# Another static order of all steps of a 16-batch decoder layer

### Which function is being tuned?

```python
def bit_linear(x, w):
    x_scale = clip(max(abs(x), axis=-1), 1e-05, None)
    x_q = clip(round(x / x_scale * 127), -128, 127)
    w_c = w - mean(w); w_scale = clip(mean(abs(w_c)), 1e-05, None)
    w_q = clip(round(w_c / w_scale), -1, 1)
    return einsum('bsi,oi->bso', x_q, w_q) * (w_scale * x_scale / 127)

# block 1: gated linear recurrence, then a gated network
h = rms_norm(x, g_pre)
a = sigmoid(bit_linear(h, w_a) + decay_bias)
i = sigmoid(bit_linear(h, w_i)); v = bit_linear(h, w_v)
rec = scan(a, sqrt(1 - a * a) * (i * v))          # along the tokens
ffn = bit_linear(silu(bit_linear(rms_norm(rec, g_post), w_gate)), w_down)
x = layernorm(x + (x + rec + ffn))
# block 2: cross-attention, 16 heads of 16 channels, rotary positions
Q = rope(x @ Wq.T + bq); K = rope(ctx @ Wk.T + bk); V = ctx @ Wv.T + bv
x = layernorm(x + softmax(Q K.T / 4, masked) V @ Wo.T + bo)
# block 3: three layers with weights of +1 and -1, 256(x,-x) -> 1024 -> 1024 -> 256
h = s0 * (concat(x, -x) @ W0); h = relu(h) * 2
h = s1 * (h @ W1); h = relu(h) * 2
x = layernorm(x + s2 * (h @ W2))
```

### What does the change do?

All entries of TIMES, BEGIN and PACE get other numbers, so every engine's queue and the rings' slot assignment may be in another order, in all stages and batches. The instructions are the same. The new tables come from an order search whose cost of a small GpSimd operation has the time that it waits for the running VectorE operation. In batch 0, by the tables: the ScalarE step of kT stood at 40.4, ahead of rqT (43.2) and gate0 (46.5), and now stands at 51.0, behind rqT (44.2), gate0 (48.3) and gate1 (48.8). GpSimd's w:wq stood behind cn and cg and now stands ahead of w:wk, w:sq and stat2.

```diff
 TIMES = {
     "weights": """
-        w:s V-302.832 P-10.472 | w:m V-82.877 A-38.813 P0.144 | w:a V-79.589 | w:iv V10.845
-        w:g1 A-27.715 P5.285 | w:g2 V-46.123 A16.04 P15.948 | w:gate V23.006 | w:down G26.652
-        w:bv P24.641 A25.749 | w:bias P27.626 V33.797 | w:h0 P35.393 | w:h1 P81.876 | w:h2 P30.079
-        w:h3 P77.817 | w:h4 P24.945 | w:h5 P33.385 | w:h6 P88.972 | w:h7 P32.752 | w:h8 P88.613
-        w:h9 P32.711 | w:h10 P86.165 | w:h11 P31.158 | w:h12 P41.458 | w:h13 P75.561 | w:h14 P68.144
-        w:h15 P89.694 | w:h16 P81.542 | w:h17 P32.548 | w:h18 P31.224 | w:h19 P55.069 | w:h20 P85.072
-        w:h21 P43.801 | w:h22 P61.135 | w:h23 P40.074 | w:h24 P46.056 | w:h25 P36.397 | w:h26 P37.827
-        w:h27 P40.077 | w:h28 P83.335 | w:h29 P47.006 | w:h30 P47.844 | w:h31 P52.831
-        w:mask V28.943 S29.384 P31.924 | w:sgn V13.952 | w:k0 V43.95 | w:k2 V26.037 | w:k1.0 A33.478
-        w:k1.1 A37.336 | w:k1.2 A38.562 | w:k1.3 A63.517 | w:rope G12.447 P14.638 A18.332
-        w:bqk P19.19 A20.407 | w:sq A17.184 P25.262 V28.738 G32.36 | w:bs G33.2 A60.694 | w:tab V33.378
+        w:s V-214.91 P-25.64 | w:m V-142.672 A-108.945 P-14.864 | w:a V-47.327 | w:iv V4.268
+        w:g1 A-106.106 P-12.344 | w:g2 V-47.06 A7.933 P-11.612 | w:gate V20.038 | w:down G23.264
+        w:bv P25.973 A27.412 | w:bias P26.991 V28.402 | w:h0 P38.298 | w:h1 P47.95 | w:h2 P68.222
+        w:h3 P92.333 | w:h4 P25.022 | w:h5 P34.526 | w:h6 P70.367 | w:h7 P30.043 | w:h8 P79.104
+        w:h9 P47.477 | w:h10 P81.073 | w:h11 P47.866 | w:h12 P35.691 | w:h13 P81.239 | w:h14 P47.81
+        w:h15 P87.705 | w:h16 P49.505 | w:h17 P33.952 | w:h18 P77.058 | w:h19 P44.654 | w:h20 P78.472
+        w:h21 P30.866 | w:h22 P29.837 | w:h23 P35.786 | w:h24 P41.233 | w:h25 P42.457 | w:h26 P40.327
+        w:h27 P37.003 | w:h28 P54.313 | w:h29 P30.122 | w:h30 P28.388 | w:h31 P84.718
+        w:mask V30.3 S26.895 P30.279 | w:sgn V8.031 | w:k0 V45.897 | w:k2 V35.525 | w:k1.0 A31.579
+        w:k1.1 A36.456 | w:k1.2 A39.341 | w:k1.3 A68.346 | w:rope G4.747 P5.045 A19.954
+        w:bqk P18.727 A22.835 | w:sq A18.667 P23.735 V29.438 G33.95 | w:bs G36.664 A38.898
+        w:tab V39.385 | w:wk G33.021 | w:wq G28.888""",
     "recurrent": """
-        loadx S35.247 | scale A6.193 G-5.503 V-2.838 | stat1 G12.554 | round V13.012
-        xqT P15.769 A18.905 | iv0 P20.613 A21.454 V22.273 | iv1 P23.79 A26.541 V25.9 | a P19.291 A20.294
-        aT P23.121 A25.636 | sq A27.56 | ivT P26.901 V30.633 | cum V31.5 | recur V32.056
-        rec P33.818 A35.922 V33.395 | max2 V35.64 | stat2 G33.576 | round2 V36.667 | rqT P37.964 A41.876
-        gate0 P40.701 A45.094 V46.973 | gate1 P42.062 A45.277 V47.217 | stat3 G50.494 | round3 V48.125
-        sqT P51.168 A53.428 | down P55.03 V56.844 | bn V58.314 G68.593 | x1 V65.581""",
+        loadx S39.393 | scale A1.099 G-1.539 V-2.464 | stat1 G12.978 | round V13.27 | xqT P15.911 A18.44
+        iv0 P20.096 A22.47 V22.404 | iv1 P24.356 A26.995 V26.344 | a P18.485 A20.278
+        aT P22.558 A25.292 | sq A27.344 | ivT P27.486 V29.704 | cum V30.793 | recur V31.299
+        rec P33.404 A36.433 V33.237 | max2 V34.191 | stat2 G35.209 | round2 V37.728 | rqT P39.216 A41.67
+        gate0 P41.965 A45.704 V46.856 | gate1 P42.829 A46.145 V47.591 | stat3 G56.268 | round3 V47.983
+        sqT P51.369 A53.478 | down P55.148 V55.912 | bn V58.458 G64.862 | x1 V64.153""",
     "keys": """
-        loadc S39.178 | kT P37.434 A40.219 | v P53.051 A54.66 | rotk G47.474 | kp A49.731 G58.291
-        kput S18.55 | kget S34.488""",
+        loadc S45.111 | kT P37.153 A41.434 | v P51.935 A54.684 | rotk G49.904 | kp A50.276 G54.417
+        kput S27.658 | kget S38.101""",
     "context": """
-        cn A16.553 P19.326 V21.848 G29.535 | cg G31.775""",
+        cn A18.864 P20.877 V22.023 G39.915 | cg G43.135""",
...
 BEGIN = {
     "weights": [0],
-    "recurrent": [1.192, 52.876, 93.297, 138.874, 186.585, 233.962, 281.99, 329.381,
-                  377.05, 423.519, 470.538, 518.898, 567.272, 613.821, 662.745, 709.477],
-    "keys": [1.594, 27.9, 99.905, 145.213, 194.7, 239.491, 289.558, 337.401,
-             382.149, 428.583, 476.772, 526.474, 573.633, 622.236, 669.999, 717.958],
...
+    "recurrent": [1.914, 52.9, 94.106, 139.545, 187.359, 235.631, 283.663, 331.608,
+                  378.557, 425.364, 473.479, 522.124, 569.775, 617.181, 665.614, 712.437],
+    "keys": [10.943, 28.131, 101.35, 149.355, 195.116, 242.429, 292.133, 339.75,
+             386.31, 433.582, 481.898, 529.124, 577.322, 623.244, 672.063, 721.412],
...
 PACE = {
     "weights": [1],
-    "recurrent": [1.004, 1, 1.001, 1.013, 1, 1, 1, 1, 1, 1, 1, 1, 1, 1.004, 0.983, 1.03],
-    "keys": [0.73, 0.923, 0.979, 1.02, 1, 1, 1, 1, 1, 1, 1, 1, 1, 0.949, 0.908, 1.08],
-    "context": [0.398, 0.546, 0.464, 0.525, 1, 1, 1, 1, 1, 1, 1, 1, 1, 0.928, 0.91, 1.238],
...
+    "recurrent": [1.015, 1.014, 1.001, 1.013, 1, 1, 1, 1, 1, 1, 1, 1, 1, 0.998, 0.984, 1.03],
+    "keys": [0.79, 0.968, 0.993, 0.826, 1, 1, 1, 1, 1, 1, 1, 1, 1, 1.174, 1.005, 1.106],
+    "context": [0.63, 0.275, 0.466, 0.826, 1, 1, 1, 1, 1, 1, 1, 1, 1, 0.2, 0.907, 0.932],
...
```

More of the change, by code:

```diff
@@ L81 @@
-        w:wk G33.638 | w:wq G42.38""",
-    "recurrent": """
-        loadx S35.247 | scale A6.193 G-5.503 V-2.838 | stat1 G12.554 | round V13.012
-        xqT P15.769 A18.905 | iv0 P20.613 A21.454 V22.273 | iv1 P23.79 A26.541 V25.9 | a P19.291 A20.294
-        aT P23.121 A25.636 | sq A27.56 | ivT P26.901 V30.633 | cum V31.5 | recur V32.056
-        rec P33.818 A35.922 V33.395 | max2 V35.64 | stat2 G33.576 | round2 V36.667 | rqT P37.964 A41.876
-        gate0 P40.701 A45.094 V46.973 | gate1 P42.062 A45.277 V47.217 | stat3 G50.494 | round3 V48.125
-        sqT P51.168 A53.428 | down P55.03 V56.844 | bn V58.314 G68.593 | x1 V65.581""",
+        w:s V-214.91 P-25.64 | w:m V-142.672 A-108.945 P-14.864 | w:a V-47.327 | w:iv V4.268
@@ L89 @@
     "keys": """
-        loadc S39.178 | kT P37.434 A40.219 | v P53.051 A54.66 | rotk G47.474 | kp A49.731 G58.291
-        kput S18.55 | kget S34.488""",
+        loadc S45.111 | kT P37.153 A41.434 | v P51.935 A54.684 | rotk G49.904 | kp A50.276 G54.417
+        kput S27.658 | kget S38.101""",
     "context": """
-        cn A16.553 P19.326 V21.848 G29.535 | cg G31.775""",
+        cn A18.864 P20.877 V22.023 G39.915 | cg G43.135""",
     "queries": """
-        x1T P63.889 A66.442 | xb G90.868 | q P68.183 A68.734 | rotq G73.169 V70.323 | qa V71.594
@@ L96 @@
-        qp A76.099 V74.882 | qput S44.983 | qget S51.584""",
+        x1T P64.156 A66.245 | xb G98.992 | q P68.324 A70.448 | rotq G71.805 V71.441 | qa V71.967
+        qp A75.131 V74.052 | qput S45.574 | qget S49.01""",
     "scores": """
-        score0 P88.33 V90.541 | score1 P90.299 V91.079 | score2 P90.72 V94.359 | score3 P92.926 V97.378
-        score4 P98.128 V100.433 | score5 P98.719 V100.508 | score6 P104.055 V106.054
-        score7 P104.082 V109.473 | max P112.282 A115.368 V115.2 | maxrow S84.953""",
+        score0 P88.674 V92.349 | score1 P91.876 V92.421 | score2 P92.159 V94.413
@@ L101 @@
+        score3 P93.906 V98.036 | score4 P99.273 V100.904 | score5 P99.446 V102.019
+        score6 P104.221 V106.132 | score7 P104.665 V109.315 | max P113.561 A116.09 V115.968
+        maxrow S86.605""",
     "values": """
-        exp0.0 P117.598 A119.694 | exp0.1 P117.721 A120.404 | pv0 P121.231 | exp1.0 P119.969 A122.536
-        exp1.1 P120.16 A123.473 | pv1 P123.098 A127.866 | exp2.0 P121.867 A124.041
-        exp2.1 P121.94 A125.572 | pv2 P123.971 | exp3.0 P123.1 A125.759 | exp3.1 P123.835 A125.799
@@ L105 @@
-        pv3 P128.309 A132.961 | oTok P129.648 V134.899 | oT P134.434 A137.271 | wo P139.007 V140.586
-        bn2 V140.628 G146.459 | x2 V145.088""",
-    "network": """
[L108 to L115, removed]
+        exp0.0 P116.142 A118.544 | exp0.1 P116.218 A118.716 | pv0 P119.976 | exp1.0 P119.679 A121.72
@@ new lines @@
+        exp1.1 P120.288 A121.921 | pv1 P124.195 A128.11 | exp2.0 P120.686 A123.63
+        exp2.1 P123.273 A126.651 | pv2 P124.591 | exp3.0 P124.028 A127.241 | exp3.1 P125.04 A128.346
+        pv3 P129.91 A133.326 | oTok P131.187 V135.337 | oT P135.367 A139.477 | wo P139.384 V141.396
+        bn2 V141.48 G148.081 | x2 V144.834""",
+    "network": """
+        x2T P145.055 A147.33 V147.308 | l0_0 P150.92 A153.482 V155.104 | l0_1 P152.836 A154.791 V155.132
+        l0_2 P154.868 A157.147 V156.423 | l0_3 P155.284 A157.488 V157.339 | l1_0.0 P157.939
+        l1_0.1 P158.837 | l1_0.2 P160.734 | l1_0.3 P161.416 A164.899 V165.269 | l1_1.0 P162.248
+        l1_1.1 P165.169 | l1_1.2 P165.472 | l1_1.3 P165.492 A167.046 V167.765 | l1_2.0 P166.144
+        l1_2.1 P168.603 | l1_2.2 P169.782 | l1_2.3 P173.96 A179.428 V179.209 | l1_3.0 P177.608
+        l1_3.1 P178.359 | l1_3.2 P181.166 | l1_3.3 P184.71 A188.532 V187.137 | l2.0 P190.314
+        l2.1 P191.737 | l2.2 P191.838 | l2.3 P195.643 V197.819 | bn3 V204.269 G211.899 | out A228.549
```

(33 more changed lines are left out.)

### Where does the old version spend its time?

One profiled execution on the slowest core, in us unless ns is written; L12 is line 12 of the kernel. 1 busy time (PEld: TensorE's weight loads), 2 busy tenths in 40 slices (PEclk: granted clock), 3 DMA queues, 4 the chain that ended last, 5 costly groups with the idle time before them and its releaser, 6 DMA issues.

```text
span 837.5 us, 18127 instructions
## 1 busy us (share of the span) xinstructions
PE 776.1 (93%) x6893; PEld 571.7 (68%) x6926; DVE 612.0 (73%) x1199; ACT 580.6 (69%) x960; POOL 311.1 (37%) x562
## 2 busy tenths in 40 slices
PE   1987668999999999999999999999999999999996
PEld 1544326686777868686867778686868677776675
DVE  5855777696968787887969697878878696957242
ACT  7755585859597777869595967778695959564622
POOL 6884334252515334253425153342524251430010
PEclk9999899999999999999999999999999999999999
DMA  9003011202020211112020202111120201020000
GB/s 304 14 22 111 14 33 31 61 14 78 24 80 14 71 33 46 58 38 65 15 78 27 78 14 71 33 46 58 42 62 15 77 27 52 14 65 14 13 2 26
DMA packets 53029, 40.69 MB, mean 49 GB/s; under 512 B 7344, under 2 KB 52432, under 8 KB 52944
## 3 DMA queue, kind: packets, MB, share of 16 engines
q1 hardware_dynamic: 52944, 39.53, 15.7%
HBM read 26.66 MB, written 12.59 MB: 47 GB/s over the span
## 4 chain that ended last, share of the span: by engine, by line
PE 82%; DVE 7%; ACT 4%; POOL 4%; issue 2%; ACTq 0%; POOLq 0%; DVEq 0%
PE bankC L1328 28%; PE bankA L1273 7%; PE bankC L1312 6%; PE bankC L1344 6%; PE bankA L1187 6%; PE bankA L1194 6%; PE bankA L1122 5%; PE slotB L1260 4%; PE bankA L1103 4%; PE slotB L1242 4%; DVE nmax L1634 2%; PE bankA L1113 2%; PE slotB L1284 2%; PE bankA L1159 1%; PE bankC L1360 1%
## 5 line engine op out<-in xcount | busy, mean ns | idle before, releaser
L1328 PE MATMUL bankC<-h0h,w 128*128 128x256 f16 x1024 | 233.1, 273 | 0.5 <-DVE h0l L1678 0.5
L1328 PE MATMUL bankC<-h0l,w 128*128 128x256 f16 x1024 | 232.3, 273 | 0.0
L1634 DVE TENSOR_REDUCE nmax<-slotB 128x4 f32<-128x1024 f32 x128 | 152.5, 1214 | 16.0 <-PE slotB L1242 14.5
L979 ACT ACTIVATE pr<-slotB,cscale 128x1024 f32<-128x1024 f32 x128 | 137.4, 1117 | 10.8 <-PE slotB L1260 10.3
L1328 PEld LDWEIGHTS bankC<-h0h,w 128*128 128x128 f16 x1024 | 100.0, 98 | 34.0 <-issue 19.3
L1328 PEld LDWEIGHTS bankC<-h0l,w 128*128 128x128 f16 x1024 | 100.3, 98 | 16.0
L1273 PE MATMUL bankA<-pr,v_aug 128*32 128x256 f32 x1024 | 69.4, 389 | 0.0
L758 POOL TENSOR_TENSOR qt<-qb,turn 128x256 f32<-128x256 f32 x32 | 22.7, 730 | 116.7 <-ACT qb L933 116.7
L1678 DVE SCALAR_TENSOR_TENSOR h0l<-bankC,h0h 128x512 f16<-128x512 f32 x64 | 43.6, 688 | 28.5 <-ACT h0h L1009 28.2
L1678 DVE SCALAR_TENSOR_TENSOR h1l<-bankC,h1h 128x512 f16<-128x512 f32 x64 | 43.4, 679 | 25.2 <-ACT h1h L1009 25.2
L1312 PE MATMUL bankC<-xh,w 128*128 128x256 f16 x256 | 58.5, 273 | 2.2 <-DVE h0l L1678 1.3
(11 more groups left out here) (251 smaller groups left out, 1763.6 us busy)
## 6 DMA issues: line engine op xcount, KB each, us to landing
x<-in_x SPq DMA_DIRECT2D x16, 256.0 KB, 3.0
cT<-in_ctxT SPq DMA_DIRECT2D x16, 256.0 KB, 3.0
scr<-kpart SPq DMA_DIRECT2D x16, 256.0 KB, 2.3
k_st<-scr SPq DMA_DIRECT2D x32, 128.0 KB
scr<-qpart SPq DMA_DIRECT2D x16, 256.0 KB, 2.4
q_st<-scr SPq DMA_DIRECT2D x32, 128.0 KB, 2.7
out<-x SPq DMA_DIRECT2D x16, 256.0 KB, 2.1
k_st<-scr SPq DMA_DIRECT2D x32, 64.0 KB
```

Source lines behind the costliest of these rows:

```text
L979: act.activation(pr[i % 2][:, c, :, :].rearrange("p h s -> p (h s)"), slotB[ringB.slot(g, name)][:, :], ACT.Exp, scale=cscale[:, g:g + 1])\
L1328: ins = pe.matmul(bankC[ringC.slot(g, name)][:, e * T:(e + 1) * T], w_1[:, i // 2, (2 * m + e) * P:(2 * m + e + 1) * P], (h0h, h0l)[i % 2] ...
L1634: dve.tensor_reduce(nmax[:, 0:H * NT].rearrange("p (a q b n) -> p q n a b", a=2, q=NHG, b=2)[:, hg, n], slotB[ringB.slot(g, name)][:, :].r ...
```

### How fast was the old version?

| | us |
|---|---|
| median of three runs (lowest, highest) | 840.23 (840.09, 844.5) |
| the profiled execution | 839.26 |
| its span in the trace | 837.5 |
| TensorE busy | 776.1 (93%) |
| VectorE busy | 612.0 (73%) |
| ScalarE busy | 580.6 (69%) |
| GpSimd busy | 311.1 (37%) |

### What did the forecast say?

The prediction took TensorE to bound the middle and the chain through the other engines the start. From 840.2 us it took 2.2 us for the start and nothing for the middle: 838.0 us, range 831.5 to 845.5 us.

### Faster or slower?

The edit hardly moved the run time (-0.4%).

The changed kernel took 839.06 us (median of 12 runs, 836.66 to 840.41), the kernel before 842.03 us in the same series (12 runs, 840.09 to 845.18). The ratio is 0.996, 95% interval 0.9947 to 0.9973: 3.0 us, or 0.4%, faster.

The account below looks back on a forecast made before the run.

Parts of the forecast that it names:

- Nothing counted from the middle: 13 windows from 141 to 752 us, TensorE busy 46.56 of 47 us: at most about 6 us to win, none counted.
- 5.2 us off ScalarE ahead of rqT of batch 0: Batch 0, around 42 to 48 us: keys' copy behind rqT and both gates removes 4.16 us wait and 1.02 us copy.
- 2.5 us of it given back on GpSimd: Batch 0: w:wq's reordering now stands ahead of the statistics on busy GpSimd, estimated to cost some 2.5 us.
- net 2.7 us: Batch 0 at rqT: 5.2 us off ScalarE less some 2.5 us coming back through GpSimd.
- 2.2 us of that at the end: Of batch 0's net 2.7 us, 2.2 us counted on in total time, as batches 1 and 2 have own waits.
- the start: Up to 141 us, TensorE works 95.5 us and other engines carry the chain: an order can win; 2.2 us counted.
- The strongest way to the other side: Later keys, new score and exponential ranks: 0.4 us more in 13 middle windows, 5.2 us; start gain lost too, 845.4 us.

### Why was the prediction right in the number and wrong in the place?

- **Main cause of the 3.0 us.** 2.6 us of them come from the place of one step of ScalarE in the regular batches: the copy of the weighted values out of PSUM (the pv1 step, output oS) now stands ahead of the last exponential of its batch. Before, TensorE's transposes for rqT (the input of a later batch's gate matmuls) waited for the bank that this copy frees, 0.28 us in each of 13 batches. The kernel before with that one step moved took 839.04 us, ratio 0.9955 (0.9937 to 0.9973), the same as the whole change at 839.06 us; the changed kernel with it moved back took 846.54 us. Between the third blocks of batch 0 and batch 15 it is 667.85 us before, 665.27 us after and 665.18 us with the copy alone.
- **Nothing counted from the middle: the step that failed.** The prediction read TensorE busy 46.56 of 47 us as full, capped what an order could win there at 6 us, and put it at zero. 2.6 us came from it. The busy share could not show it: the rows draw a matmul 0.27 us long and the next starts 0.11 us later, so their union covers a gap of up to some 0.16 us whole and takes that much off a longer one. Before, the 0.39 us between two starts left about 0.12 us undrawn, and no listed wait. So the 0.44 us left idle in a window were no bound on what an order can win either: from 140 to 760 us TensorE's drawn busy share is 99.2% before and 99.1% after, although the same work took 2.6 us less. The Trainium skill (Perfetto Trace Analysis, Tensor Engine Instruction (MATMUL, LD_WEIGHTS)) says that the end of a matmul is estimated by the profiler and not observed; this case's rows agree, with records of 0.27 us that start 0.11 us apart.
- **5.2 us off ScalarE ahead of rqT of batch 0, 2.5 us of it given back on GpSimd, net 2.7 us.** The mechanism and the net were right, both terms somewhat large: the copy of rqT went from 46.81 to 43.97 us, 2.8 us. With the keys' step of batch 0 alone moved in the kernel before it came at 42.11 us, so the move by itself is worth 4.7 us and 1.9 us came back. The statistics on GpSimd began 1.6 us later (39.77 to 41.40 us), where 2.5 us were estimated.
- **2.2 us of that at the end.** Over-sized. Already at x1T of batch 0, the copy that opens its second block, only 1.1 us were left (63.27 to 62.14 us). The traces cannot compare the rest directly, because the clock in the start differed: three profiles with the old tables in the start reached the third block of batch 0 at 136.74, 139.39 and 140.43 us, three with the new ones at 136.74, 138.42 and 139.36 us (one of each three has ScalarE's copy moved). Worked out from the medians: a run's time exceeds its span by 1.8 us, so the start takes 842.0 - 1.8 - 667.9 - 32.9 = 139.4 us before and 839.1 - 1.8 - 665.3 - 33.4 = 138.6 us after, some 0.8 us less. Runs at equal mean clock, 0.979 to 0.981, give a little more: 842.4 us before (median of 10 runs) and 839.1 us after (6 runs), 3.3 us in all and so 1.2 us for the start. The move of the keys' step alone gave 1.5 us (840.94 us, ratio 0.9982, 0.9964 to 1.0), at a median clock of 0.986 against 0.981, and taking it out of the changed kernel cost 4.5 to 4.7 us (843.76 us). How large the start's share is stays uncertain by about 1 us, as the clock there moves a run by 3 us.
- **What the prediction did not have:** the end, from the last batch's third block on, is 0.5 us longer (32.91 to 33.41 us; 33.35 to 33.43 us in all four profiled kernels that have the new end). Which change of order lengthens it was not followed. The sum is -0.8 - 2.6 + 0.5 = -2.9 us against 3.0 us measured.
- **That the number came near is luck.** The forecast of -2.2 us had the start as its only term, and the start gave about 0.8 us; the middle, put at nothing, gave 2.6 us. The forecast of 838.0 us also set out from 840.2 us, the median of three runs, where that of twelve is 842.0 us, and its range of 831.5 to 845.5 us held both kernels.
- **The strongest way to the other side,** new ranks that make TensorE wait 0.4 us more in every regular batch, was the right kind of mechanism with the wrong sign. With the copy put back behind the exponential in the changed kernel it happened: 0.48 to 0.68 us in each batch, 7.2 us in all.
- **GpSimd waiting for VectorE,** the cost that the new order was searched with, explains none of the 2.6 us: moving ScalarE's copy alone, with GpSimd's and VectorE's queues untouched, gives them all. The 2.40 us of the small operation of batch 0 are there in both traces, each time beside a VectorE operation of 2.3 us that starts within 0.02 us of it, and the 128 small operations of three lines sum to 67.1 us before and 70.0 us after. The Trainium skill (SBUF — State Buffer, Who interferes with whom) has a VectorE instruction with two SBUF inputs contend with a GpSimd instruction that reads SBUF; this trace agrees as far as it goes: 2.40 us beside a VectorE difference of two SBUF operands, where the median of the 16 operations of this line is 0.41 us. A search can find a better order for a reason that is not in its new cost.

### What carries over to other kernels?

On a saturated TensorE, read the distances between the starts of matmuls at every change of kind, not the busy share and not the list of waits: a repeated 0.39 us where 0.11 us is usual, ending just after another engine's copy, is a bank freed too late. Then move the copy that frees the bank ahead of work nobody waits for as urgently, and test that one move alone; here it was worth as much as the whole reordering. Test an order by moving one step: the two kernels joined from halves of both orders were 16 and 19 us slower than the kernel before, and their totals answered nothing.

### What did the runs show of the hardware that was not expected?

- The same kernel has a spread of 6 us: the 15 runs of the kernel before go from 839.2 us at a mean granted clock of 0.990 to 845.3 us at 0.977. The profiles put it into the start. There TensorE's work has gaps (28.4 of 42 us busy from 94 to 136 us before), and the clock of 10 us windows between 40 and 130 us fell below 1.00, at places and by amounts that differ from one profiled kernel to the next, down to 0.50, which is the lower level (1.2 GHz) for the whole window. The regular stretch ran at 1.00 in all six profiles that have one order throughout, and took 667.85 and 667.83 us in the two with the old order there. One profile of each kernel would have given 0.4 us instead of 3.0 us.
- From the end of ScalarE's copy to the start of the transposes that need its bank it is 0.14 to 0.15 us in each of the 13 batches of the two kernels where they wait (439.89 to 440.03 us before; 444.57 to 444.71 us with the copy put back in the changed kernel), and the rest of the delay is the copy's own place in its queue.
